# The opening of a fused attention and expert kernel: q and k stored ahead of h, K of batch 0 loaded from ScalarE's queue, statistics finished by GpSimd, batch 1 projected inside stage 0

### What does this kernel compute?

```python
mod = (silu(c) @ wmod).reshape(16, 6, 1, 128)           # sa, ca, ga, sb, cb, gb of each batch
h = layernorm(x) * (1 + ca) + sa                         # x: [16, 512, 128], mean and variance over 128
Q, K, V = (h @ W.T).reshape(16, b, s, 8)                 # 16 heads of 8
out = softmax(Q @ K.T) @ V                               # 512 x 512 for each head
y = out + h
x = x + ga * (y - mean(y)) / sqrt(var(y) + 1e-5)         # over a whole batch
h = layernorm(x) * (1 + cb) + sb
x = x + gb * experts(h)                                  # top 2 of 8, silu(h w1 + b1) * (h w2 + b2), then w3
```

### What was edited?

SyncE issues the load of x for batch 1 first, then stores each part of q and of k of batch 0 as soon as that part is split, and h after them. ScalarE issues the eight loads of K of batch 0 on its own queue, after v of batch 0 is evacuated and before it norms x of batch 1. The projections of batch 1 move from ahead of stage 0 to its steps 0, 1, 2 and 3; those of batch 2 move from steps 1, 2, 4 and 6 to 5, 6, 7 and 10, and ScalarE norms x of batch 2 at step 4. VectorE only takes the statistics of batches 3 to 15, and GpSimd combines the two halves of each (mean, and variance with 1e-5 added) in eight small operations. GpSimd's splits of q and k of batch 1 move behind the ones written into Kt, these operations and the long power. The tiles that hold x wait for the statistics, not for the means.

```diff
--- before.py
+++ after.py
@@ -80,7 +80,8 @@
     uses += [(q, what, b + 2, 0) for q, what in ((2, "x_turn"), (3, "q"), (4, "k"), (12, "v"))]
     if b == 0:
         uses = [u for u in uses if u[2] == 0]
-        uses += [(q, what, 2, 0) for q, what in zip((1, 2, 4, 6), FRONT)]
+        uses += [(q, what, 1, 0) for q, what in zip((0, 1, 2, 3), FRONT)]
+        uses += [(q, what, 2, 0) for q, what in zip((5, 6, 7, 10), FRONT)]
     if b == NB:
         uses = [u for u in uses if u[1] not in ("z_turn", "max_rows") or u[2] == b - 1]
         uses += [(2, "count", 0, 0), (3, "count", 1, 0)]
@@ -88,7 +89,7 @@
 
 
 def misc_table():
-    order = [(what, f, 0) for f in range(2) for what in FRONT]
+    order = [(what, 0, 0) for what in FRONT]
     for b in range(NB + 1):
         order += [u[1:] for u in misc_uses(b)]
     order += [
@@ -172,7 +173,9 @@
 
         probs = sb("probs", [P, 8, S])
 
-        x_stats = sb("x_stats", [P, 2, TT, 6])
+        x_stats = sb("x_stats", [P, NB, TT, 6])
+        x_apart = sb("x_apart", [P, (NB - 3) * TT])
+        x_inner = sb("x_inner", [P, (NB - 3) * TT])
         x_mv = sb("x_mv", [P, NB * TT, 2])
         x_ve = sb("x_ve", [P, NB * TT])
         x_rstd = sb("x_rstd", [P, NB * TT])
@@ -336,6 +339,7 @@
         s_x_first = [sem(f"s_x_first{i}") for i in range(4)]
         s_x_stats = sem("s_x_stats")
         s_x_mv = sem("s_x_mv")
+        s_x_halves = sem("s_x_halves")
         s_x_ve = sem("s_x_ve")
         s_x_rstd = sem("s_x_rstd")
         s_x_shift = sem("s_x_shift")
@@ -543,7 +547,7 @@
                 if b >= BUFS:
                     sp.wait_ge(s_b, (b - BUFS + 1) * STEPS)
                 elif b:
-                    sp.wait_ge(s_x_mv, NB * TT)
+                    sp.wait_ge(s_x_stats, NB * TT)
                 sp.wait_ge(s_q_stored, (b + 1) * PARTS * DMA)
                 for group, i, part, count in Q_SLOTS:
                     for a in range(2):
@@ -558,8 +562,6 @@
                 buf = b % BUFS
                 if b >= BUFS:
                     sp.wait_ge(s_b, (b - BUFS + 1) * STEPS)
-                elif b == 0:
-                    sp.wait_ge(s_clear, 3)
                 else:
                     sp.wait_ge(s_clear_odd, 2 * b)
                 sp.wait_ge(s_k_stored, (b + 1) * PARTS * DMA)
@@ -761,16 +763,21 @@
                 sp.dma_start(bias_sb[:, 2 * HC], b3.rearrange("e d -> d e"), allow_slow_non_contiguous=True)\
                     .then_inc(s_bias_in, DMA)
 
+            x_load(1)
+            for i in range(PARTS):
+                sp.wait_ge(s_split_q[(0, 2, 3)[i]], 1)
+                sp.dma_start(q_dram[0, i].rearrange("d n g s -> g d n s"),
+                             q_parts[:, i].rearrange("c (n s) -> c n s", s=TOK)).then_inc(s_q_stored, DMA)
+            for i in range(PARTS):
+                sp.wait_ge(s_split_k[(0, 2, 3)[i]], 1)
+                sp.dma_start(k_dram[0, i].rearrange("d n g s -> g d n s"),
+                             k_parts[:, i].rearrange("c (n s) -> c n s", s=TOK)).then_inc(s_k_stored, DMA)
             front_store(0, "x_turn")
-            x_load(1)
-            front_store(0, "q")
-            front_store(0, "k")
             q_load(0)
-            k_load(0)
             front_store(0, "v")
+            v_load(0)
             x_load(2)
             front_store(1, "x_turn")
-            v_load(0)
             front_store(1, "q")
             front_store(1, "k")
             front_store(1, "v")
@@ -883,6 +890,23 @@
                 at = slice(TT * first, TT * last)
                 pool.wait_ge(s_x_ve, x_group(first) + 1)
                 pool.tensor_tensor(x_rstd[:, at], x_ve[:, at], neg_half[:, at], ALU.pow).then_inc(s_x_rstd, 1)
+
+            def x_halves(first):
+
+                at = slice(TT * first, NB * TT)
+                even, odd = (x_stats[:, first:NB, :, 3 * k:3 * k + 3].rearrange("p b t c -> p (b t) c") for k in range(2))
+                pool.wait_ge(s_x_stats, NB * TT)
+                pool.tensor_tensor(x_mv[:, at, 0], even[:, :, 1], odd[:, :, 1], ALU.add).then_inc(s_x_halves, 1)
+                pool.tensor_tensor(x_apart[:], even[:, :, 1], odd[:, :, 1], ALU.subtract).then_inc(s_x_halves, 1)
+                pool.tensor_tensor(x_inner[:], even[:, :, 2], odd[:, :, 2], ALU.add).then_inc(s_x_halves, 1)
+                pool.wait_ge(s_x_halves, 3)
+                pool.tensor_scalar(x_mv[:, at, 0], x_mv[:, at, 0], 0.5, None, ALU.mult).then_inc(s_x_mv, (NB - first) * TT)
+                pool.tensor_tensor(x_apart[:], x_apart[:], x_apart[:], ALU.mult).then_inc(s_x_halves, 1)
+                pool.tensor_scalar(x_inner[:], x_inner[:], 1.0 / D, EPS, ALU.mult, ALU.add).then_inc(s_x_halves, 1)
+                pool.wait_ge(s_x_halves, 5)
+                pool.tensor_scalar(x_apart[:], x_apart[:], 0.25, None, ALU.mult).then_inc(s_x_halves, 1)
+                pool.wait_ge(s_x_halves, 6)
+                pool.tensor_tensor(x_ve[:, at], x_inner[:], x_apart[:], ALU.add).then_inc(s_x_ve, 1)
 
             def f_sums(f):
 
@@ -1118,16 +1142,17 @@
             pool.wait_ge(s_clear, 3)
             x_power(1, 2)
             x_power(2, 3)
-            split_q(1)
-            split_k(1)
             pool.memset(rows[:], 0.0).then_inc(s_idle_row, 1)
             idle_rows(0)
             pool.wait_ge(s_idle_row, 2)
-            pool.wait_ge(s_x_mv, NB * TT)
+            pool.wait_ge(s_x_stats, NB * TT)
             set_ones(pool, 1, s_clear_odd)
             set_ones(pool, 2, s_clear_odd)
             pool.wait_ge(s_clear_odd, 4)
+            x_halves(3)
             x_power(3, NB)
+            split_q(1)
+            split_k(1)
             over_stages(pool, stage)
 
             def scatter_y(n):
@@ -1211,16 +1236,14 @@
                     dve.wait_ge(s_x_in, DMA)
                 else:
                     dve.wait_ge(s_x_first[b // 4], DMA)
-                if b >= 2:
-                    dve.wait_ge(s_x_mv, TT * (b - 1))
                 src = x_in if b == 0 else x_first[b // 4][:, b % 4]
                 for t in range(TT):
-                    dve.bn_stats(x_stats[:, b % 2, t], src[:, t]).then_inc(s_x_stats, 1)
+                    dve.bn_stats(x_stats[:, b, t], src[:, t]).then_inc(s_x_stats, 1)
 
             def front_sum(b):
                 dve.wait_ge(s_x_stats, TT * (b + 1))
                 for t in range(TT):
-                    dve.bn_aggr(x_mv[:, TT * b + t], x_stats[:, b % 2, t]).then_inc(s_x_mv, 1)
+                    dve.bn_aggr(x_mv[:, TT * b + t], x_stats[:, b, t]).then_inc(s_x_mv, 1)
 
             def front_variance(first, last):
                 at = slice(TT * first, TT * last)
@@ -1629,9 +1652,6 @@
             front_shift(2, 3)
             for b in range(4, NB):
                 front_stats(b)
-                front_sum(b - 1)
-            front_sum(NB - 1)
-            front_variance(3, NB)
             over_stages(dve, stage)
 
 
@@ -1820,6 +1840,8 @@
                         front_norm2(b - 3, (0, 1))
                     if r == 13 and has(b, 1, WCOPY):
                         expert_first(b - 1)
+                    if r == 4 and b == 0:
+                        front_norm(2, range(TT))
                     if r == 14 and has(b, 2, NB - 1):
                         end_z(b - 2)
                     if r == 10 and has(b, 3, NB):
@@ -1846,14 +1868,24 @@
                     if r <= LAG and (r + QUADS - LAG) % 4 == 0 and has(b, 1, NB):
                         copy_o(b - 1, (r + QUADS - LAG) // 4 - 1)
 
+            def k_load():
+
+                act.wait_ge(s_clear, 3)
+                act.wait_ge(s_k_stored, PARTS * DMA)
+                for group, i, part, count in K_SLOTS:
+                    for a in range(2):
+                        row = HALF * a + group + SPREAD * DK * i
+                        rows = slice(row, row + SPREAD * DK * count - group, SPREAD)
+                        act.dma_start(Kt[0][rows].rearrange("r n q -> r (n q)"),
+                                      k_dram[0, part:part + count, :, N8 * a:N8 * a + N8]
+                                      .rearrange("i d n g s -> (i d) (n g s)")).then_inc(s_k_landed[0], DMA)
+
             front_norm(0, range(TT))
             act.wait_ge(s_mod, 1)
             for what in FRONT:
                 evacuate(what, 0)
+            k_load()
             front_norm(1, range(TT))
-            for what in FRONT:
-                evacuate(what, 1)
-            front_norm(2, range(TT))
             over_stages(act, stage)
 
 
@@ -2086,10 +2118,8 @@
             for j in range(3):
                 ins = pe.transpose(bank[1][0:NB, D * j:D * j + D], mod[:, 3 + j], ident[:])
             ins.then_inc(s_mod_turn, 1)
-            for f in range(2):
-                for what in FRONT:
-                    if (what, f) != ("x_turn", 0):
-                        fill(what, f)
+            for what in FRONT[1:]:
+                fill(what, 0)
             pe.wait_ge(s_mod_rows, 1)
             over_stages(pe, stage)
```

### What does the profiler show before the change?

One profiled execution on the slowest core, in us unless ns is written; L12 is line 12 of the kernel. 1 busy time (PEld: TensorE's weight loads), 2 busy tenths in 40 slices (PEclk: granted clock), 3 DMA queues, 4 the chain that ended last, 5 costly groups with the idle time before them and its releaser, 6 DMA issues. The chain is left out here.

```text
span 1113.9 us, 19337 instructions
## 1 busy us (share of the span) xinstructions
PE 959.2 (86%) x5725; PEld 364.9 (33%) x5725; DVE 913.0 (82%) x1989; ACT 813.7 (73%) x1549; POOL 671.0 (60%) x1061
## 2 busy tenths in 40 slices
PE   4699888989989999898999989898799999699970
PEld 2122212222222222222222222222125666476640
DVE  5788988989999999999999999999856577355666
ACT  2128877888888888888898888888776677477640
POOL 3833132665856667576675856636546767777772
PEclk9999998999999999999999999999879999899995
DMA  8759666656566665565655666533332454454556
GB/s 209 132 145 235 130 204 123 134 153 116 163 111 159 147 131 163 97 167 135 137 164 109 167 125 139 141 82 91 86 107 70 138 177 123 146 150 125 191 170 240
DMA packets 369049, 159.63 MB, mean 143 GB/s; under 512 B 290656, under 2 KB 333552, under 8 KB 365232
## 3 DMA queue, kind: packets, MB, share of 16 engines
q1 hardware_dynamic: 347376, 122.06, 47.9%
q0 software_dynamic: 9088, 18.76, 4.9%
q10 hardware_dynamic: 12480, 17.57, 4.5%
HBM read 87.85 MB, written 71.82 MB: 143 GB/s over the span
## 5 line engine op out<-in xcount | busy, mean ns | idle before, releaser
L1246 DVE TENSOR_REDUCE neg_max<-bank 128x1 f32<-128x512 f32 x1024 | 642.4, 681 | 59.4 <-PE bank L2005 57.6
L1775 ACT ACTIVATE probs<-bank 128x512 f32<-128x512 f32 x1024 | 544.8, 607 | 89.0 <-PE bank L2017 86.0
L2005 PE MATMUL bank<-Kt,Qt 48*128 48x512 bf16 x1024 | 342.1, 398 | 63.1 <-DVE neg_max L1246 47.0
L2017 PE MATMUL bank<-Qt,Kt 51*128 51x512 bf16 x1024 | 336.7, 392 | 9.9 <-ACT probs L1775 9.0
L2030 PE MATMUL bank<-probs,Vt 128*16 128x512 f32 x2048 | 275.8, 611 | 0.0
L2005 PEld LDWEIGHTS bank<-Kt,Qt 48*128 48x128 bf16 x1024 | 74.8, 94 | 404.4 <-DVE neg_max L1246 369.8
L1137 POOL DMA_INDIRECT y_dram<-y_rows,row_in x156 | 154.1, 988 | 57.3 <-issue 44.2
L1062 POOL DMA_INDIRECT rows_dram<-rows,slot x128 | 127.1, 993 | 45.5 <-issue 29.8
L1908 ACT ACTIVATE probs<-bank,w3b_cur 128x512 f32<-128x512 f32 x78 | 53.6, 688 | 56.1 <-PE bank L2055 56.1
L2017 PEld LDWEIGHTS bank<-Qt,Kt 51*128 51x128 bf16 x1024 | 76.8, 93 | 49.8 <-ACT probs L1775 43.9
L1661 DVE SCALAR_TENSOR_TENSOR probs<-bank,w3b_cur,probs 128x512 f32<-128x512 f32 x78 | 58.3, 749 | 38.2 <-ACT probs L1908 38.2
(11 more groups left out here) (237 smaller groups left out, 1229.5 us busy)
## 6 DMA issues: line engine op xcount, KB each, us to landing
o_dram<-o_sb ACTq DMA_DIRECT2D x64, 256.0 KB, 2.8
row_in<-rows_dram SPq DMA_DIRECT2D x39, 260.0 KB, 2.8
Qt<-q_dram SPq DMA_DIRECT2D x64, 128.0 KB
Kt<-k_dram SPq DMA_DIRECT2D x64, 128.0 KB
y_in<-y_dram SPq DMA_DIRECT2D x16, 512.0 KB, 4.7
q_dram<-q_parts SPq DMA_DIRECT2D x48, 128.0 KB, 4.7
k_dram<-k_parts SPq DMA_DIRECT2D x48, 128.0 KB, 5.5
rows_dram<-rows SPq DMA_DIRECT2D x4, 1040.0 KB, 5.5
```

What stands on the lines that cost most here:

```text
L1246: dve.tensor_reduce(neg_max[:, side, a, col:col + 1], score_a[m % 3][:], AX_X, ALU.max, negate=True).then_inc(s_max, 1)
L1775: act.activation(probs[:, 4 * (j % 2) + (k ^ 1)], score_b[n % 3][:], ACT.Exp).then_inc(s_exp, 1)
L2005: pe.matmul(score_a[m % 3][:], Qt[b % BUFS][first:first + ROWS, n, P * c:P * c + P], Kt[b % BUFS][first:first + ROWS, n], start=True, stop ...
L2017: pe.matmul(score_b[m % 3][:], Kt[b % BUFS][first:first + ROWS + PARTS, n, P * c:P * c + P], Qt[b % BUFS][first:first + ROWS + PARTS, n], ...
```

### What were the times without the change?

| of the kernel before | |
|---|---|
| time, median of 3 (lowest, highest) | 1114.36 us (1113.06, 1116.38) |
| the profiled execution's own time, its span | 1115.69 us, 1113.9 us |
| busy share of the span: PE, DVE, ACT, POOL | 86%, 82%, 73%, 60% |
| maximum of a 128x512 bank, DVE | 681 ns mean, x1024, 642.4 us busy |
| store of one part of k, issue to landing, median of the kernel | 5.5 us |
| DMA share 24.00 to 29.30, 29.30 to 32.00, 35.20 to 38.00 us | 0.86, 0.92, 0.54 |

### What was expected?

Stages were taken as a chain, stage 0 starting when K of batch 0 lands and VectorE's maxima setting the pace to step 12. -4.2 + 5.7 = +1.5 us; forecast 1115.5 us, range 1110.5 to 1119.5.

### Faster or slower?

Run time went up by 0.91%.

The changed kernel is slower by about nine microseconds: 1123.37 us (1119.96 to 1130.86, 10 runs) beside 1114.17 us for the kernel before (1112.23 to 1116.63, 10 runs). The ratio is 1.0091, 95% interval 1.0066 to 1.0116.

A forecast was written before the change was run, and what follows sets the result against it.

The forecast's parts named there:

- Pass A 4.2 us earlier: Opening before stage 0: pass A, which waits for K of batch 0, starts near 38.5 us, 4.2 us earlier.
- starting K's loads on a queue of their own: Opening: ScalarE's queue starts K's loads some 2.7 to 3 us sooner than SyncE's start at 35.21.
- taking the store of h out of the way: Opening: the store of h leaves the path, x's load takes its place in a full queue; about 1.2 us.
- Four more fills in stage 0, 5.7 us: Stage 0, steps VectorE paces: four more fills leave it idle, 1.31 + 3 x 1.45 = 5.7 us.
- Splits of batch 1 late, but harmless: GpSimd's splits start after the power, near 53 us; batch 1's Q and K land near 79, before stage 1 near 92.
- 9.39 us of slack just used up: GpSimd's idle time before the second split of maxima: batch 2's splits, slipping with x of batch 3, just use it up.
- the one way to lose that was named: GpSimd's slack overdrawn, second split of maxima late, TensorE waits another 3 us at stage 1's start: 1119 us.

### Why was the prediction wrong?

The prediction was 1115.5 us, no change, in a range up to 1119.5; measured were 1123.37. **The main cause of the 9 us is a delay on SyncE's in-order queue. It comes from GpSimd's late splits of q and k of batch 1, and it is paid in stage 2, where VectorE waits 6.4 us for den, the softmax sums of batch 0, which SyncE loads from DRAM.** With the seven loads of expert weights issued early, in a stretch where SyncE stood idle, and nothing else changed, the changed kernel took 1114.23 us, and VectorE did not wait for den; the same move in the kernel before gained nothing (1112.9 beside 1112.54).

*Pass A 4.2 us earlier.* It was to come from starting K's loads on a queue of their own (2.7 to 3 us) and from taking the store of h out of the way (1.2). The start of the loads was right, 32.21 us where 32.5 was forecast, beside 35.21 before. The landing was not: pass A started 1.1 us earlier. With both queues open the eight K loads ended their issue at 38.15 instead of 40.17, but TensorE started 3.4 us after that end instead of 2.5; with batch 1 projected ahead of stage 0 again, 5.2 us. So 3.0 us of earlier issue became 1.1 us. The Trainium skill states on its page DMA: Bandwidth & Descriptors, section Issuing engines are not separate DMA queues, that starting DMAs on several engines at once only saves the time of issuing, since all run on the same 16 DMA engines. The trace agrees that only issue time was won; why the last K load needed 0.9 us more is open, for the DMA share from 35.2 us on was 0.66 and then 0.44 in the changed kernel, so the engines were not full. And the store of h gave 0.5 us at the issue (the stores of k start at 23.16 instead of 23.65), because the load of x in its place was held as long, 3.41 us beside 3.50; of this 0.2 us were left when the last store of k had landed (32.13 instead of 32.29).

*Four more fills in stage 0, 5.7 us.* The mechanism was right, the size too large: stage 0 became 4.2 us longer up to step 12. A projection costs VectorE 1.45 us as forecast, a transposition 0.3 to 0.5 and not 1.31, since in the kernel before TensorE had also waited 0.8 us for the normed x there. That these fills decide the result is refuted: with all of them in place the changed kernel with early expert loads took 0.7 us more than the kernel before, which the interval of 0.3% does not tell from nothing. The two misses cancel in part: for step 12 the forecast was -4.2 + 5.7 = +1.5 us, and it came to -1.1 + 4.2 = +3.1. (The forecast of 1115.5 also lies 0.4 below its own sum, 1114.36 + 1.5.)

*Splits of batch 1 late, but harmless.* This step failed. The prediction followed the delay (splits near 53 us: 52.49) to Q and K of batch 1, and found them in time, which was right. It followed it on through the load of x of batch 3 to GpSimd's splits of batch 2 and the second split of maxima, and found 9.39 us of slack just used up, which was right too (1.77 us of it were left), though that load slipped 11 us (66.87 to 77.82) and not 9. It did not follow SyncE's queue on from there to the load of den. Ahead of that load stand the stores of batch 2, the expert weights, Q and K of batch 2, the stores of batch 3 and v, all late. In the kernel before SyncE issued den at 134.52 and VectorE took its reciprocal at 139.08; in the changed one it was issued at 144.80 and VectorE waited until 148.57. Late splits put into the kernel before (with batch 2's four fills moved behind them, so that none waits for a split) cost 13.5 us (1127.05 beside 1113.58) with no fill added. Of these some 6 us were lost by the start of stage 2, where the slack of the maxima was overdrawn, and 10 more by its step 4, of which 5 came back later in the stage. With the splits of the changed kernel ahead of the long power, so 3.3 us earlier, den was issued 4.8 us earlier, the wait was 1.4 us, and the kernel took 1117.58 us.

*Why the cost is 9 us and not only 6.4.* VectorE came to the reciprocal 3.0 us late, the balance of stage 0, and then waited: 10.3 us of late issue, less these 3.0, less the slack that the kernel before had, are the wait. That slack was under 1 us by an estimate: 134.52 + 3.8 us from issue to use, as in the changed kernel, is 138.3, beside 139.08. So 10.3 - 3.0 - 0.8 = 6.5, beside 6.4 measured. The reciprocal is then 9.5 us later than before (148.57 and 139.08), and the lateness of den alone sets this: the 3.0 us of stage 0 lie inside it, for had VectorE come earlier, it would have waited longer. This is why early expert loads win back about 9 us with all fills in place (9.1 by the medians, 8.5 beside each set's own kernel before, each good to about 3 us). In the profiled executions the distance is 10.9 us at step 4 and at step 8 of stage 2, and 6.8 at stage 3. Of the 4.1 us between, 3.9 lie in steps 8 to 12, where the profiled execution of the kernel before took 16.5 us and those of all six other kernels 11.4 to 13.6, the kernel before with early expert loads among them. Against that one the changed kernel is 10.6 us later at stage 3. What the fills cost once the delay is gone is open within the noise: with early expert loads the changed kernel took 1114.23 us, the kernel before 1113.58 in the same set, and the one with batch 1 ahead of stage 0 again 1111.5.

*The range.* Its upper end took 3 us for the one way to lose that was named. The slacks on GpSimd and on SyncE were used up by the same delay, and only one was looked at. Of SyncE's there was, by the estimate above, under 1 us: the kernel before issues den only 4.6 us ahead of its reciprocal.

### What carries over to other kernels?

When a change delays work that an in-order queue carries, follow the queue to its end and not only to the transfer that was delayed: list what is issued behind it, and compare each with the time its reader wants it. A stretch in which the queue stands idle ends the list only if what it waits for is not itself late through the same queue: here SyncE stood 7.6 us idle, waiting for a split that needed a load of its own, and handed on all 11 us. A queue that stands idle early and is full later can be repaired by moving a load that depends on nothing into the idle gap, which here was worth 9 us. And a second queue gave at most the issue time back: 1.1 of 3.0 us here, and in a kernel with more traffic beside it (DMA share 0.84 to 0.91) nothing.

### What did the runs show of the hardware?

- Eight loads of K on ScalarE's queue beside eight of Q on SyncE's: the issue took 5.8 to 5.9 us instead of 5.0, and the last one was in use 3.4 to 5.2 us after its issue instead of 2.5.
- The power of 1/sqrt on GpSimd for 128x52 elements took 8.7 us, more than the eight operations that combine the statistics together (40.94 to 43.77, 2.8 us). It is what the splits waited behind.
- One execution of the changed kernel had the granted clock at 0.76 from 461 to 475 us, a mean of the two levels 2.4 and 1.2 GHz, in a stretch like any other of the attention (TensorE was busy for 12.1 of the 13 us ahead of it, at a clock of 1.00), and was 3.2 us later after it.
